# Target attention: key loads one chunk further ahead, query matmul and GpSimd products moved to the front of a round

## What was changed

SyncE's list asks for the first key chunk of round r+2 in round r, between the value tiles, from round three on; before, only the last rounds did so. GpSimd does both key products of round r+1 ahead of all four spreads of round r. TensorE makes the query of round r+2 right behind the placing of round r. VectorE takes the reciprocal of a round after the next softmax, and ScalarE takes up the query copy, the exponentials and the mask cast earlier in a round.

```diff
--- before.py
+++ after.py
@@ -160,22 +160,24 @@
             load_values(0, 2, True)
             load_values(0, 3, True)
             load_keys(1, 1, False)
-            with sp.Fori(1, ROUNDS - 3) as r:
+            for r in (1, 2):
                 load_keys(r + 1, 0, False)
                 load_values(r, 0, False)
                 load_values(r, 1, False)
                 load_keys(r + 1, 1, False)
+                if r == 2:
+
+                    load_keys(r + 2, 0, False)
                 load_values(r, 2, False)
                 load_values(r, 3, False)
-
+            with sp.Fori(3, ROUNDS - 2) as r:
+                load_keys(r + 1, 1, False)
+                load_values(r, 0, False)
+                load_values(r, 1, False)
+                load_keys(r + 2, 0, False)
+                load_values(r, 2, False)
+                load_values(r, 3, False)
             last = ROUNDS - 1
-            load_keys(last - 1, 0, False)
-            load_values(last - 2, 0, False)
-            load_values(last - 2, 1, False)
-            load_keys(last - 1, 1, False)
-            load_keys(last, 0, False)
-            load_values(last - 2, 2, False)
-            load_values(last - 2, 3, False)
             load_keys(last, 1, False)
             for t in range(RT):
                 load_values(last - 1, t, False)
@@ -212,13 +214,11 @@
                     own[:, :].unsqueeze(1).to_broadcast([P, LI, TB]), ALU.mult).then_inc(spread_ready[t], 1)
 
             def body(r, first):
-                pool.wait_ge(keys_in[0], 16 * (r + 1))
-                multiply(r + 1, 0)
-                for t in range(RT - 1):
+                for c in range(CHUNKS):
+                    pool.wait_ge(keys_in[c], 16 * (r + 1 + c))
+                    multiply(r + 1, c)
+                for t in range(RT):
                     spread_weights(r, t, first)
-                pool.wait_ge(keys_in[1], 16 * (r + 2))
-                multiply(r + 1, 1)
-                spread_weights(r, RT - 1, first)
 
             pool.wait_ge(key_pieces_in, 16 * len(KEY_PIECES))
             multiply(0, 0)
@@ -226,15 +226,9 @@
             multiply(0, 1)
             pool.wait_ge(own_ready, 1)
             body(0, True)
-            with pool.Fori(1, ROUNDS - 2) as r:
+            with pool.Fori(1, ROUNDS - 1) as r:
                 body(r, False)
 
-            pool.wait_ge(keys_in[0], 16 * (ROUNDS - 1))
-            multiply(ROUNDS - 1, 0)
-            pool.wait_ge(keys_in[1], 16 * ROUNDS)
-            multiply(ROUNDS - 1, 1)
-            for t in range(RT):
-                spread_weights(ROUNDS - 2, t, False)
 
         @block.vector
         def _(dve):
@@ -289,20 +283,20 @@
             with dve.Fori(1, ROUNDS) as r:
                 dve.wait_ge(keys_in[0], 16 * r)
                 chunk(r, 0)
-
-                invert(r - 1)
                 dve.wait_ge(keys_in[1], 16 * (r + 1))
                 chunk(r, 1)
                 softmax(r)
 
+                invert(r - 1)
+
             nc.vector.memset(credit[:, 0:1], 0.0).then_inc(multiplied, CHUNKS)
-            invert(ROUNDS - 1)
             for t in range(RT):
                 dve.wait_ge(weights_ready, ROUNDS + 1)
                 dve.wait_ge(cross_ready, RT * (ROUNDS - 2) + t + 1)
                 nc.vector.tensor_tensor(
                     spread[:, t, :, :], weights[:, t, :].unsqueeze(2).to_broadcast([P, LI, TB]),
                     own[:, :].unsqueeze(1).to_broadcast([P, LI, TB]), ALU.mult).then_inc(spread_ready[t], 1)
+            invert(ROUNDS - 1)
 
         @block.scalar
         def _(act):
@@ -379,25 +373,22 @@
                     return mask_raw[:, r, :]
                 return mask_raw[:, bass.ds(r, 1), :].rearrange("p r x -> p (r x)")
 
-            def body(r, first, left, early):
-                evacuate(r, 0, first)
+            def body(r, first, left):
                 if left == 2:
                     stage_target(r + 2, target_t[:, bass.ds((r + 2) * P, P)], False)
+                    copy_query(r + 2, False)
+                evacuate(r, 0, first)
                 evacuate(r, 1, first)
+                if left:
+                    exps(r + 1, False)
+                if left == 2:
+                    cast_mask(r + 2, raw_mask(r + 2), False)
                 evacuate(r, 2, first)
-                if left == 2:
-                    copy_query(r + 2, False)
-                if early:
-                    exps(r + 1, False)
                 evacuate(r, 3, first)
                 copy_mixed(r)
-                if left and not early:
-                    exps(r + 1, False)
                 store_out(r, first)
                 if left:
                     copy_weights(r + 1, False)
-                if left == 2:
-                    cast_mask(r + 2, raw_mask(r + 2), False)
 
             act.wait_ge(folded, 1)
             nc.scalar.copy(w_query[:, :], mixed_ps[0:D, 0:D]).then_inc(folded_copied, 1)
@@ -418,15 +409,13 @@
             exps(0, True)
             copy_weights(0, True)
             cast_mask(1, raw_mask(1), False)
-            body(0, True, 2, False)
-            with act.Fori(1, ROUNDS - 3) as r:
-                body(r, False, 2, False)
-
-            body(ROUNDS - 3, False, 2, True)
+            body(0, True, 2)
+            with act.Fori(1, ROUNDS - 2) as r:
+                body(r, False, 2)
 
             act.sem_inc(target_staged, 2)
-            body(ROUNDS - 2, False, 1, True)
-            body(ROUNDS - 1, False, 0, False)
+            body(ROUNDS - 2, False, 1)
+            body(ROUNDS - 1, False, 0)
             act.wait_ge(out_stored, 16 * ROUNDS)
 
         @block.tensor
@@ -507,14 +496,14 @@
 
             with pe.Fori(0, ROUNDS) as r:
                 place_weights(r)
+
+                pe.wait_ge(multiplied, CHUNKS * (r + 2))
+                make_query(r + 2)
                 cross_products(r, 0)
                 cross_products(r, 1)
                 pick(r, 0)
                 cross_products(r, 2)
                 pick(r, 1)
-
-                pe.wait_ge(multiplied, CHUNKS * (r + 2))
-                make_query(r + 2)
                 cross_products(r, 3)
                 pick(r, 2)
                 pick(r, 3)
```

## What the kernel has to compute

```python
q = target_key @ W_target.T
k = jnp.einsum('bld,ed->ble', item_keys, W_item)
v = jnp.einsum('bld,ed->ble', item_values, W_value)
scores = jnp.einsum('bd,bld->bl', q, k) / scaler          # scaler = 8
scores = scores + -100000000.0 * (1.0 - mask)
w = jax.nn.softmax(scores, axis=1)
return jnp.einsum('bl,bld->bd', w, v)
```

## Where the time went without the edit

| what | value |
|---|---|
| device time, median of 3 (range) | 510.49 us (509.18 to 510.86) |
| the profiled execution: its time, its span | 511.66 us, 509.5 us |
| moved by DMA | 212.52 MB, mean 417 GB/s over the span |
| VectorE / GpSimd / TensorE / ScalarE busy | 77% / 61% / 46% / 16% |
| key chunk: GpSimd product, VectorE product, VectorE sum | 4.27, 4.82, 6.82 us |
| one spread on GpSimd, on VectorE (last round) | 2.88, 1.82 us |
| 800 KB key load, issue to landing, shortest | 4.4 us |
| chain of waits: share of key loads | 50% |

### Profiler output for the unedited kernel

The page is one execution under the profiler, slowest core; times in us unless marked ns, Lnnn a source line. Parts: engine busy times, 40 slices in busy tenths (PEclk is TensorE's granted clock), DMA queues, the critical chain, the costliest instruction groups (busy, mean ns, idle before and its releaser), DMA issues.

```text
span 509.5 us, 15472 instructions
## 1 busy us (share of the span) xinstructions
PE 235.7 (46%) x6749; PEld 209.5 (41%) x6749; DVE 394.4 (77%) x128; ACT 79.5 (16%) x296; POOL 308.5 (61%) x99
## 2 busy tenths in 40 slices
PE   2115455546453453554336453463554436506357
PEld 1105345445342443443235442453444335405356
DVE  1988698977887777887777887777987777887944
ACT  1031020202102030110202102030110202003021
POOL 1609649493956838486483956838587483953910
PEclk9965758567777777757776675767657676557788
DMA  9999999999999999999999999999999999999992
GB/s 355 416 432 432 418 425 423 433 421 428 431 443 420 424 426 429 431 438 430 420 426 430 430 432 437 424 421 430 429 432 434 433 418 427 422 405 417 426 424 115
DMA packets 17429, 212.52 MB, mean 417 GB/s; under 512 B 4080, under 2 KB 4240, under 8 KB 5264
## 3 DMA queue, kind: packets, MB, share of 16 engines
q1 hardware_dynamic: 14912, 211.77, 97.8%
q10 hardware_dynamic: 2512, 0.69, 0.6%
HBM read 211.93 MB, written 0.52 MB: 417 GB/s over the span
## 4 chain that ended last, share of the span: by engine, by line
DMA 50%; DVE 35%; POOL 5%; issue 4%; PE 3%; ACT 1%; SPq 1%; DVEq 0%; POOLq 0%
DMA key<-in_r_item_keys 50%; DVE dots L272 20%; DVE key L267 14%; POOL key L200 3%; PE cross L491 2%; POOL spread L210 2%; PE placed_ps L476 1%; SPq L151 0%; ACT exps_sb L343 0%; DVE spread L303 0%; PE mixed_ps L500 0%; DVE scores L278 0%; PE out_ps L506 0%; PE query L445 0%; SPq L133 0%
## 5 line engine op out<-in xcount | busy, mean ns | idle before, releaser
L200 POOL TENSOR_TENSOR key<-key,query_sb 128x1920 f32<-128x1920 f32 x32 | 136.5, 4266 | 169.2 <-DMA key<-in_r_item_keys 150.7
L491 PE MATMUL cross<-value,spread 128*32 128x64 f32 x6400 | 150.4, 273 | 181.2 <-issue 93.3
L267 DVE TENSOR_TENSOR key<-key,query 128x4480 f32<-128x4480 f32 x32 | 154.2, 4819 | 94.5 <-DMA key<-in_r_item_keys 82.4
L491 PEld LDWEIGHTS cross<-value,spread 128*32 128x32 f32 x6400 | 141.5, 146 | 193.2 <-issue 181.8
L272 DVE TENSOR_REDUCE dots<-key 128x100 f32<-128x6400 f32 x32 | 218.2, 6820 | 3.3 <-POOL key L200 2.3
L210 POOL TENSOR_TENSOR spread<-weights,own 128x1600 f32<-128x1600 f32 x60 | 171.8, 2884 | 7.9 <-ACT weights L354 7.9
L476 PE MATMUL placed_ps<-exps_sb,place 128*128 128x200 f32 x128 | 45.8, 535 | 55.0 <-ACT exps_sb L343 54.8
L361 ACT COPY crossed<-cross 128x64 f32<-128x64 f32 x64 | 13.6, 213 | 304.8 <-PE cross L491 304.7
L476 PEld LDWEIGHTS placed_ps<-exps_sb,place 128*128 128x128 f32 x128 | 37.5, 310 | 57.3 <-ACT exps_sb L343 56.9
L343 ACT ACTIVATE exps_sb<-scores,shift 32x200 f32<-32x200 f32 x64 | 29.4, 459 | 33.1 <-DVE shift L281 31.9
L500 PE MATMUL mixed_ps<-fold,crossed 128*64 128x32 f32 x128 | 21.3, 252 | 3.4 <-ACT crossed L361 2.4
(11 more groups left out here) (31 smaller groups left out, 36.3 us busy)
## 6 DMA issues: line engine op xcount, KB each, us to landing
value<-in_r_item_values SPq DMA_DIRECT2D x63, 1600.0 KB, 21.9
key<-in_r_item_keys SPq DMA_DIRECT2D x31, 3200.0 KB, 18.7
key<-in_r_item_keys SPq DMA_DIRECT2D x4, 800.0 KB, 7.0
mask_raw<-in_r_mask SPq DMA_DIRECT2D x1, 1600.0 KB, 19.6
value<-in_r_item_values SPq DMA_DIRECT2D x1, 768.0 KB, 11.6
out<-out_sb ACTq DMA_DIRECT2D x16, 32.0 KB, 10.7
value<-in_r_item_values SPq DMA_DIRECT2D x1, 512.0 KB, 12.2
target_sb<-in_r_target_key SPq DMA_DIRECT2D x1, 384.0 KB, 19.5
```

Of the source, the lines that this page charges most:

```text
L200: nc.gpsimd.tensor_tensor(key_sb[c][:, 0:PI, :], key_sb[c][:, 0:PI, :], query_sb[:, :].unsqueeze(1).to_broadcast([P, PI, D]), ALU.mult).th ...
L267: nc.vector.tensor_tensor(key_sb[c][:, PI:, :], key_sb[c][:, PI:, :], query[:, 0:D].unsqueeze(1).to_broadcast([P, CI - PI, D]), ALU.mult). ...
L491: last = nc.tensor.matmul(cross[t % 2][q:q + TB, 0:D], spread[:, t, i, :], value_sb[t][:, i * D:(i + 1) * D], start=(i < COLS), stop=(i >= ...
```

## On the chip

Change in run time: +0.66%.

The changed kernel took 514.45 us (median of 10, 513.88 to 516.34) against 511.29 us (median of 10) for the kernel before on the same chips: ratio 1.0066, 95% interval 1.0045 to 1.0088, so 3.2 us slower. The profiled execution took 513.88 us, its span is 511.8 us (509.5 before). The bytes are the same 212.52 MB, now at a mean of 415 GB/s.

A forecast was written before the change was run, and what follows sets the result against it. The kernel was taken as bound by its loads: 510.49 us plus 4.5 for the dry queue, plus 0.5 for the keys-ahead transition, less 2.2 at the end made 513.3, lowered to 512.8 us, range 509.0 to 515.5.

The forecast's parts named there:

- The cause: Round 0: the load queue runs empty once, outweighing a shorter end; slower by over 0.3% was given chance 0.54.
- When the first value tile comes free and SyncE can ask again: Round 0: after GpSimd's second product, a spread and the first cross products, at about 66.0 us; before, asked at 52.03.
- dry term: Round 0: load queue empty for 2.1 us plus about 2.4 us to start again, a cost of 4.5 us.
- shaded by another 0.5: Sum of 513.3 us lowered to 512.8, since loads still draining may hide part of the restart in round 0.
- The restart: Round 0, after the queue is empty: an 800 KB load needs 4.4 us to land, 1.9 for bytes, so about 2.4.
- The transition to keys further ahead: Slow stretch of 410 GB/s near 450 us only moves to rounds 2 to 4; tighter asks there add 0.5 us.
- The end: Last rounds: less is left to compute after the last loads, a gain of 2.2 us.
- The earlier evacuation: End: round 15's exponentials no longer stand ahead of round 14's last evacuation, which cost TensorE 1.73 us.
- the query out of the way: End: the query matmul of 0.43 us leaves the gap between the last cross products.
- the reciprocal: End: VectorE no longer holds the last key chunk behind round 14's reciprocal; part of the 2.2 us gain.

## Afterwards

### Why the prediction was right, and where its terms were off

**The cause: right.** The kernel is bound by its loads, and the new order holds back the asks for new ones in its first round. The forecast was that the load queue runs empty in round 0 and that this outweighs a shorter end, 512.8 us. The kernel took 514.45 us against 511.29, ratio 1.0066 (1.0045 to 1.0088). The main cause is that dry queue: from 61 to 67 us the loads moved 48 GB/s in place of 408. GpSimd's two products before the spreads, put alone and in round 0 alone into the kernel before, cost 5.7 us (516.39 against 510.67 us, ratio 1.0120, 1.0082 to 1.0159), and with round 0 put back into its old order the changed kernel took 511.14 us against 510.5.

**When the first value tile comes free and SyncE can ask again: right.** Forecast about 66.0 us from the end of the product, one spread and one set of cross products; SyncE asked at 65.34. The forecast laid this to GpSimd alone. TensorE's query, put ahead of the cross products, would hold them nearly as long: with GpSimd's round 0 alone put back they started at 60.20 in place of 62.25, and the kernel still took 512.56 us against 510.5, ratio 1.0052.

**The size of the dry term: too small.** Forecast 4.5 us (2.1 us empty and 2.4 us to restart), then shaded by another 0.5; by bytes it cost 5.4 us. The step that failed is the moment at which the queue is empty. It was read from the kernel before, where the first key chunk of round 2 had landed by 63.95. But there two value tiles had been asked for at 52 us and shared the DMA engines with it. Without them it was through at about 61.2 us. So the queue stood empty for 4.1 us before the ask, not 2.1; the kernel before ran at 422 GB/s and not 429 in that stretch, which is why the bytes give 5.4 and not 6.0. The restart was rather shorter than forecast: from 65.34 to about 67.2, 1.9 us. And no part of it was hidden: from 63 to 66 us the loads moved 5 GB/s.

**The transition to keys further ahead: not shown that it moves.** The forecast had the slow stretch near 450 us move to the early rounds and added 0.5 us for it. The rate did fall to 407 GB/s from 105 to 140 us (1.5 us; the first key chunk of round 4 is now asked for at 111.84 us, in round 2) and rose from 414 to 425 GB/s from 440 to 500 us (1.5 us back). But with the load list of before in the changed kernel the late stretch ran at 424 GB/s as well, and 75 to 140 us lost 1.6 us where the changed kernel lost 2.0: (435-406)*30/429 less (430-425)*35/429. In the kernel before with GpSimd's round 0 alone changed these 65 us lost nothing (430 and 431 GB/s). So, by these profiles, most of the early loss comes with the new order of the rounds behind the first, and a smaller part at most with the list.

**The end: right in direction, too small, and partly for another reason.** Forecast a gain of 2.2 us; from the last key product on GpSimd to the end it went from 38.7 to 35.2 us. The earlier evacuation (the placing began 3.3 us after the last GpSimd spread, 5.3 before) and the query out of the way (0.4) were counted, and came out near their forecast of 1.73 and 0.43. Not counted was the placing of the last round: 2.99 us before, 1.59 after. The granted clock stood at 0.72 of full speed on average from 489 to 495 us before, between the two levels of 1.2 and 2.4 GHz, and at 1.00 from 492 to 498 us after. This part is not firmly the change's: the kernel before with only TensorE's round 0 written out also placed in 1.59 us. And the reciprocal did not hold the last key chunk, as the forecast had it. It takes 0.15 us; VectorE was still summing the chunk before, which had started late, at 463.58, because its query came only at 463.33. After the change that chunk was worked off on landing. This needs the new load list and not the order of computing alone: with the list of before in the changed kernel VectorE came to it 4.0 us late again, and from GpSimd's last key product to the end it took 38.2 us, with a placing of 3.00. That kernel took 516.3 us against 510.5, ratio 1.0122 (1.0074 to 1.0170).

**Why so much of it cancels.** The trace adds up: 5.4 us lost in the dry stretch, 0.5 and 1.5 from 75 to 140 us, 1.5 won back from 440 to 500 us and 3.6 at the end make 2.3, the distance of the two spans (the medians lie 3.2 apart). The forecast's net was also 2.3 (510.49 to 512.8), and that closeness is luck: its dry term, after the shading, was 1.4 us too small, and its gain at the end was 1.4 too small as well. After the change the end is bound by the loads themselves: TensorE waits for the last value pieces, and 5.7 us lie between the last bytes and the last instruction, 9.2 before. A kernel whose loads run at 429 GB/s through its middle can lose time wherever the queue is empty, and can win only at its two ends.

**What stays open.** With round 0 alone put back, 3.3 us were still lost from 75 to 140 us, 2.2 of them from 75 to 105 us (403 GB/s), where the changed kernel moved 428. Two things meet there. The queue is thin: when the first value tile of round 2 was asked for, 8.6 us later than before, 0.9 MB were left in it and not 4.7. And TensorE, whose first round was written out, stops in cross products of round 1. The stops alone, in the kernel before, did not move the time clearly (511.56 us against 510.67, ratio 1.0016, 0.9997 to 1.0035), and the changed kernel, with 1.0 MB left at its ask (38.26 MB asked for, 391 GB/s over 95.25 us moved) and no stops, lost little there. The changed kernel with the load list of before had no stops either and still fell to 406 GB/s from 75 to 105 us. The two together fit and were not tried by themselves.

### What to carry to other kernels

Where loads set the time, read every reordering by what it does to the moment at which the load issuer can ask, and do it for the first round separately: an order that has room to spare in the steady state, here 429 GB/s before and after, can empty the queue once where the first tiles arrive late. The time at which the queue runs dry must be worked out without the loads that are then missing, since those in flight finish earlier alone. Writing the first round of a loop in its own order can pay: one product ahead of three spreads in one round cost 5.7 us, and writing TensorE's first round out cost nothing that is clear of the noise (511.56 against 510.67 us), though with round 0 put back in all engines only 3.3 of the 5.4 us came back.

### What the runs showed of the hardware

- TensorE stops in the midst of its work where it goes through a copy of the round's code for the first time. All eight kernels, the two compared and the six of the experiments, stop once in round 0 without anything to wait for, for 2.0 to 3.4 us (2.81 in the kernel before, at 54.24). In round 1 only the three kernels stop whose TensorE round 0 was written out, so that round 1 ran from another copy: 2.35, 2.73 and 1.46 us in the one whose only difference this was. Where TensorE had first waited 18 us for its query, the first 200 cross products of round 0 ran through (5.70 us) and the stop came later (2.74 us, at 72.66). The Trainium skill (Runtime: NRT & Kernel Launch, "Instruction fetch mechanics") says that each engine's sequencer fetches its code with a DMA queue of its own and that crossing a block is mostly hidden. That the stops are such fetches was not shown; if they are, 2 to 3 us show at a time here, with the DMA engines full, though the kernel's time did not move clearly.
- A small VectorE operation took 0.37 us alone and 1.35 beside GpSimd's spreads: the masking of 128x200 scores averaged 408 ns before and 1295 ns after, where from round 1 on it always falls into the four spreads. It looks like a wait and not like a slower pace: below, it ends at 489.62, just after the GpSimd spread that runs beside it (three of 2.9 us from 483.67 on, so the second ends at about 489.5). In round 1 of the kernel before it took 1.02 us, until 68.43, beside a GpSimd key product that ended at 68.21. The long products and sums kept 4.82 and 6.82 us beside GpSimd's work. The masking reads two tiles in SBUF, the product one in SBUF and the query in PSUM, and the sum reads one; whether that makes the difference was not tried. The line of the changed kernel's page, and its timeline in the last round:

```profile
L272 DVE SCALAR_TENSOR_TENSOR scores<-dots,mask_f 128x200 f32<-128x200 f32 x16 | 20.7, 1295 | 0.5
483.67 8.70 POOL L212 TENSOR_TENSOR spread<-weights,own 128x1600 f32<-128x1600 f32 x3
488.28 1.34 DVE L272 SCALAR_TENSOR_TENSOR scores<-dots,mask_f 128x200 f32<-128x200 f32 x1
```

- After a dry stretch the loads took about 1.9 us from the ask to full flow (65.34 to about 67.2, an estimate from the windows' bytes). The window from 66.4 to 66.6 us moves nothing and the one below is the first with bytes, 1.3 us after the ask began; the asking instruction itself takes 0.54 of that. The Trainium skill (DMA: Bandwidth & Descriptors, "Specifications") gives about 0.6 us to the first byte for loads from this path; counted from the end of the asking instruction the trace has 0.7 to 0.9 us, and the measurement decides.

```profile
66.60:66.80 0.20, 0.20 (x1) 1.00 3.11 576
```
